# Pairing the maxima and score rounds of an attention step, with one duplicated mask matmul

**Profile.** One profiled execution on the slowest core, in us unless ns is written; L12 is line 12 of the kernel. 1 busy time (PEld: TensorE's weight loads), 2 busy tenths in 40 slices (PEclk: granted clock), 3 DMA queues, 4 the chain that ended last, 5 costly groups with the idle time before them and its releaser, 6 DMA issues.

```text
span 2573.9 us, 58100 instructions
## 1 busy us (share of the span) xinstructions
PE 2215.4 (86%) x19238; PEld 1632.5 (63%) x19238; DVE 1766.6 (69%) x5065; ACT 1318.2 (51%) x2156; POOL 722.0 (28%) x735
## 2 busy tenths in 40 slices
PE   3999999999899499999559999999999984999991
PEld 2555555555555399999535555555555544999991
DVE  4467677777776577777655677777677766777773
ACT  1455555555554356666314555555555553666660
POOL 0001111111111346666510111111111113666664
PEclk9999999999998599999759999999999996999995
DMA  3000000000000167776610000000000004677667
GB/s 92 2 7 14 10 14 12 11 13 10 14 14 11 55 226 233 230 227 229 185 43 3 11 10 13 10 14 13 10 13 10 15 15 132 233 232 231 226 227 204
DMA packets 127770, 210.63 MB, mean 82 GB/s; under 512 B 16599, under 2 KB 98136, under 8 KB 127320
## 3 DMA queue, kind: packets, MB, share of 16 engines
q1 hardware_dynamic: 110040, 172.74, 21.0%
q0 software_dynamic: 17408, 35.95, 4.1%
q10 hardware_dynamic: 256, 1.07, 0.2%
HBM read 167.49 MB, written 42.24 MB: 81 GB/s over the span
## 4 chain that ended last, share of the span: by engine, by line
PE 38%; DVE 22%; issue 21%; POOL 13%; DMA 2%; DVEq 1%; SPq 1%; ACT 1%; POOLq 0%; ACTq 0%
POOL y_by_token L561 9%; DVE negmax L939 7%; PE ps_scores L1300 5%; PE ps_scores L1333 4%; PE ps_scores L1305 4%; POOL probs L556 3%; DVE negmax L937 3%; PE ps_scores L1350 3%; PE ps_scores L1335 2%; PE ps_work L1290 2%; PE ps_scores L1309 2%; PE ps_work L1242 2%; PE ps_o L1371 1%; PE ps_scores L1262 1%; PE ps_scores L1352 1%
## 5 line engine op out<-in xcount | busy, mean ns | idle before, releaser
L532 POOL DMA_INDIRECT x_by_slot<-rows,slot_now x256 | 247.2, 966 | 1491.3 <-DVE rows L1087 1429.1
L637 ACT ACTIVATE probs<-ps_scores 128x1536 f32<-128x1536 f32 x256 | 372.0, 1453 | 84.9 <-PE ps_scores L1352 84.3
L561 POOL DMA_INDIRECT y_by_token<-probs,y_row x288 | 338.8, 1176 | 164.6 <-POOL probs L556 117.2
L601 ACT ACTIVATE gelu<-ps_scores,w 128x256 f32<-128x256 f32 x576 | 242.0, 471 | 245.5 <-PE ps_scores L1176 244.4
L836 DVE SCALAR_TENSOR_TENSOR probs<-ps_scores,w,gelu 128x256 f32<-128x256 f32 x576 | 252.3, 479 | 154.1 <-ACT gelu L601 154.0
L937 DVE TENSOR_REDUCE negmax<-ps_scores 128x4 f32<-128x512 f32 x256 | 177.1, 692 | 258.3 <-PE ps_scores L1335 258.2
L1174 PE MATMUL ps_scores<-moe_hi 128*128 128x256 f32 x1152 | 350.5, 304 | 4.0 <-DVE moe_lo L859 4.0
L1176 PE MATMUL ps_scores<-moe_hi,moe_lo 128*128 128x256 f32 x1152 | 326.5, 283 | 0.0
L1175 PE MATMUL ps_scores<-moe_lo,moe_hi 128*128 128x256 f32 x1152 | 326.2, 283 | 0.0
L939 DVE TENSOR_REDUCE negmax<-ps_scores 128x4 f32<-128x1024 f32 x256 | 310.9, 1215 | 0.0
L1185 PE MATMUL ps_scores<-w,probs 128*128 128x128 f32 x2304 | 304.5, 275 | 2.0 <-DVE probs L836 2.0
(11 more groups left out here) (205 smaller groups left out, 4582.6 us busy)
## 6 DMA issues: line engine op xcount, KB each, us to landing
w<-in_experts SPq DMA_DIRECT2D x144, 836.0 KB, 4.3
x_slots<-x_by_slot SPq DMA_DIRECT2D x144, 130.0 KB, 4.3
w<-y_by_token SPq DMA_DIRECT2D x64, 256.0 KB, 3.8
y_by_token<-probs,y_row POOLq DMA_INDIRECT x288, 3.2
q_stack<-negmaxT SPq DMA_DIRECT2D x256, 8.0 KB
x_by_slot<-rows,slot_now POOLq DMA_INDIRECT x256, 2.3
out<-x SPq DMA_DIRECT2D x4, 1024.0 KB, 9.7
x_by_slot<-in_no_rows ACTq DMA_DIRECT2D x8, 130.0 KB, 3.4
```

The costliest lines, as they stand in the source:

```text
L532: pool.indirect_dma_start(out=x_by_slot, in_=rows[:, par, j, c, :], in_offset=None, out_offset=bass.IndirectOffsetOnAxis(ap=slot_now[:, pa ...
L561: pool.indirect_dma_start(out=y_by_token, in_=y[:, par, s_, :], in_offset=None, out_offset=bass.IndirectOffsetOnAxis(ap=y_row[:, par, s_:s ...
L637: nc.scalar.activation(probs[:, u % 2, :], scores, ACT.Exp).then_inc(a.exp, 1)
```

**Starting point.**

| quantity | value |
|---|---|
| measured time, median of 3 | 2578.18 us |
| the profiled execution's own time | 2576.92 us |
| its span | 2573.9 us |
| busy over the span: PE, DVE, ACT, POOL | 86%, 69%, 51%, 28% |
| a stretch of 740 us in the first attention stage: PE, DVE, ACT, POOL busy | 674.04, 522.23, 403.57, 104.30 us |
| the same in the second attention stage: PE, DVE, ACT, POOL busy | 682.08, 512.86, 403.60, 99.84 us |
| exponential instructions in those two stretches (4 for each step) | 120 and 121 |
| output and bias round of one step on PE | starts at 504.31 us, the next round at 505.94 us |
| a stacking round of one step on PE (4 for each step) | starts at 507.66 us, its last matmul at 508.12 us |

**Computes.**

```python
x = x + attn_a(layernorm(x))   # 16 heads of 8, causal; query mixed per head, biases on q, k, v, out
x = x + moe(layernorm(x))      # 8 experts, top 2, hidden 512, gated: gelu(x wg + b) * (x w1 + b)
x = x + attn_b(layernorm(x))   # 16 heads of 8, causal with a window of 128 keys, no biases
x = x + moe(layernorm(x))      # the same experts again

# attention, per head h:
scores = q_h @ k_h.T * 8 ** -0.5 + mask
attn = softmax(scores)         # exact row maximum, then exp, then divide by the sum
out = attn @ v_h ; y = concat(out) @ Wo.T (+ bo)
# routing: softmax(x @ router.T), the two largest kept, each token sent to its two experts
```

**Patch.**

- A step has four evenly spaced slots. Each begins with `pair_round`, which issues one maxima round and one score round together, their products interleaved over four 32-row strips. The maxima of rounds 0 and 1 are made for batch b+2, those of rounds 2 and 3 for batch b+1. In slots 0 and 1 the narrow mask of the scores is written twice; the second write puts the same values there again.
- q and k are laid out so that each stacking matmul reads one 32-row strip. There are two stacking rounds instead of four, and ScalarE copies all of their results (before, VectorE copied those of k). `q_stack`, `k_stack` and `xnT` are kept for four batches instead of two.
- The high and low parts of q and k are made by VectorE from a copy in SBUF that ScalarE leaves there.
- The output bias is added by one bf16 matmul for both tiles instead of two float32 ones. ScalarE copies y to SBUF and GpSimd adds it to x; before, VectorE added it from PSUM.
- The square root of the routing's layer norm moves from ScalarE, where it needed two table loads, to a power on GpSimd.
- Logits and counts share one bank with the stacked k and the transposed maxima, and ScalarE copies them out for VectorE.
- The two halves of the head transposes and of their normalisation are one round. The main loop has four batches to a turn.

The core of the diff:

```diff
+                def add_to_x(b):
+
+                    pool.wait_ge(a.y, b + 1)
+                    pool.sem_inc(s_turns, 1)
+                    pair = bass.ds(2 * b, QT)
+                    pool.tensor_tensor(x[:, pair, :], x[:, pair, :], y_att[:], ALU.add).then_inc(a.x, 1)
+
+                def root(r):
+
+                    pool.wait_ge(e.var, VAR_STEPS * r + VAR_STEPS - 1)
+                    pool.tensor_tensor(root_now[:], var[:], minus_half[:], ALU.pow).then_inc(e.var, 1)
+
+                def step(b, i, k):
+
+                    if live(b - 2):
+                        add_to_x(b - 2)
+                        if e:
+                            root(b - 2)
+                    if e and live(b - 5):
+                        for j in range(QT):
+                            scatter(b - 5, i, (k - 5) % 2, j)
...
+                def copy_stacks(n, i, k):
+                    act.wait_ge(a.stack_ps, 2 * n + i + 1)
+                    nc.scalar.activation(qk_stack[:, k, :, 2 * i + 1, :], ps_k, ACT.Identity,
+                                         bias=ones_rows[:, 0:1]).then_inc(a.stack, 1)
+                    nc.scalar.activation(qk_stack[:, k, :, 2 * i, :], ps_work[:], ACT.Identity,
+                                         bias=ones_rows[:, 0:1]).then_inc(a.stack, 1)
...
-                def route_root(r):
-                    act.wait_ge(e.var, VAR_STEPS * r + VAR_STEPS - 1)
-                    nc.scalar.activation(dev[:], var[:], ACT.Sqrt).then_inc(e.var, 1)
-                    nc.scalar.activation(table_col[:], zero_col[:], ACT.Exp)
+                def copy_y(b):
+                    act.wait_ge(a.y_ps, b + 1)
+                    if later(b):
+                        act.wait_ge(a.x, b)
+                    nc.scalar.copy(y_att[:], ps_work[:, 1, :].rearrange("p (t d) -> p t d", t=QT)
+                                   ).then_inc(a.y, 1)
...
+                def step(b, k):
+
+
+                    if live(b - 2):
+                        copy_oT(b - 2)
+                    if live(b):
+                        exp(b, 0)
+                    if live(b + 2):
+                        copy_stacks(b + 2, 0, (k + 2) % SPAN)
+
+                    if live(b - 1):
+                        copy_pv(b - 1)
+                    if live(b - 2):
+                        copy_y(b - 2)
+                    if live(b):
+                        exp(b, 1)
+                    if live(b + 2):
+                        copy_stacks(b + 2, 1, (k + 2) % SPAN)
+
+                    if live(b + 4):
+                        copy_xnT(b + 4, k)
+                    if live(b):
+                        exp(b, 2)
+                    if live(b + 1):
+                        copy_negmaxT(b + 1)
+                    if e and (live(b - 3) or live(b - 4)):
+                        copy_lc(b)
+                    if live(b + 3):
+                        copy_qk(b + 3)
+
+                    if live(b + 1):
+                        copy_v(b + 1, (k + 1) % 2)
                     if e and live(b - 3):
                         route_exp(b - 3)
                     if live(b):
-                        exp(b, 0)
-                    if live(m_):
-                        copy_xnT(m_, par)
-                    if live(b - 1):
-                        copy_pv(b - 1, 1)
-                    if live(b):
-                        exp(b, 1)
-                    if live(m_):
-                        split_hi(m_)
-                    if e and live(b - 2):
-                        route_root(b - 2)
-                    if live(n):
-                        copy_v(n, 1 - par)
-                    if live(b):
-                        exp(b, 2)
-                        copy_pv(b, 0)
-                    if live(n):
-                        copy_negmaxT(n)
-                    if live(b - 1):
-                        copy_oT(b - 1)
+                        exp(b, 3)
...
+                def bank_0_free(b, slot):
+
+
+                    if slot == 0 and live(b + 1):
+                        pe.wait_ge(a.max, 8 * b + 13)
+                    if slot == 1 and live(b + 1):
+                        pe.wait_ge(a.max, 8 * b + 15)
+                    if slot == 2 and live(b + 2):
+                        pe.wait_ge(a.max, 8 * b + 17)
+                    elif slot == 2 and live(b + 1):
+                        pe.wait_ge(a.max, 8 * b + 15)
+                    if slot == 3 and live(b + 2):
+                        pe.wait_ge(a.max, 8 * b + 19)
+                    bank_0_read(b, slot)
+
+                def bank_0_read(b, slot):
+
+
+                    if slot == 0 and e and live(b - 3):
+                        pe.wait_ge(e.xnT, b - 2)
+                    if slot == 1 and live(b + 2):
+                        pe.wait_ge(a.stack, 4 * b + 9)
+                    if slot == 2 and live(b + 2):
+                        pe.wait_ge(a.stack, 4 * b + 11)
+                    if slot == 3 and live(b + 1):
+                        pe.wait_ge(a.negmaxT, b + 2)
+                    if slot == 3 and e and (live(b - 3) or live(b - 4)):
+                        pe.wait_ge(e.lc, b - 2)
...
-                def stack_round(n, r, free):
-
-                    if r == 0:
-                        pe.wait_ge(*free)
-                        pe.wait_ge(a.qk_lo, n + 1)
-                    elif r == 1:
-                        if live(n - 1):
-                            pe.wait_ge(a.max, 4 * n)
-                        if e and live(n - 4):
-                            pe.wait_ge(e.xnT, n - 3)
-                    else:
-                        pe.wait_ge(a.k_stack if r % 2 else a.q_stack, 2 * n + 1)
-                    ps = ps_k if r % 2 else ps_work
-                    for i in range(2):
-                        g = 2 * (r // 2) + i
-                        mm(ps[:, i, :], sel[:, 2 * (r % 2), g, :], qk_hi[:, r % 2, :], start=True, stop=False)
-                        last = mm(ps[:, i, :], sel[:, 2 * (r % 2) + 1, g, :], qk_lo[:, r % 2, :],
-                                  start=False, stop=True)
+                def stack_round(n, i, free):
+
+                    wait(free)
+                    pe.wait_ge(a.qk_split, 2 * n + 2)
+                    bank_0_free(n - 2, i)
+                    for what in range(2):
+                        for kind, part in enumerate((qk_hi, qk_lo)):
+                            for odd, ps in enumerate((ps_work, ps_k)):
+                                g = 2 * i + odd
+                                strip = slice(g * ROWS, (g + 1) * ROWS)
+                                last = mm(ps[:, what, :], sel[strip, 2 * what + kind, g, :], part[strip, what, :],
+                                          start=(kind == 0), stop=(kind == 1))
                     last.then_inc(a.stack_ps, 1)
-                    return a.q_stack, 2 * n + r // 2 + 1
+                    return a.stack, 4 * n + 2 * i + 2
...
                 def y_round(b, free):
-                    pe.wait_ge(*free)
+                    wait(free)
+                    pe.wait_ge(a.oT, b + 1)
+                    if t == "a":
+                        mm(ps_work[:, 1, :].rearrange("p (j d) -> p j d", j=QT), all_ones[:],
+                           bo_parts[:].unsqueeze(1).to_broadcast([P, QT, D]), start=True, stop=False,
+                           skip_group_check=True)
                     for j in range(QT):
-                        last = mm(ps_work[:, 1, j * P:(j + 1) * P], oT[:, j * P:(j + 1) * P], wo_t[:], start=True,
-                                  stop=t != "a")
-                        if t == "a":
-                            last = mm(ps_work[:, 1, j * P:(j + 1) * P], ones_row[:], bo[:], start=False, stop=True)
+                        last = mm(ps_work[:, 1, j * P:(j + 1) * P], oT[:, j * P:(j + 1) * P], wo_t[:],
+                                  start=t != "a", stop=True, skip_group_check=True)
                     last.then_inc(a.y_ps, 1)
-                    return a.x, b + 1
-
-                def mask(ps, diagonal, both, side):
-
+                    return a.y, b + 1
...
+                def mask_near(ps, diagonal):
 
                     mm(ps[:, 0, :].rearrange("p (j c) -> p j c", j=G), ident_bf[:],
                        diagonal.unsqueeze(1).to_broadcast([P, G, P]), start=True, stop=False, skip_group_check=True)
+
+                def mask_wide(ps, diagonal, both, side):
...
+                def pair_round(b, u, k):
+
+
+                    n, r, kn = (b + 1, u ^ 2, (k + 1) % SPAN) if u < 2 else (b + 2, u ^ 2, (k + 2) % SPAN)
+                    maxima, scores = ps_scores[1], ps_scores[0]
+                    if live(n):
+                        if r == 0:
+                            pe.wait_ge(a.stack, 4 * n + 4)
+                        if r or later(n):
+                            pe.wait_ge(a.max, 8 * n + 2 * r)
+                        mask_wide(maxima, causal[:], window, 1)
+                    if live(b):
+                        if u == 0:
```

(136 more changed lines are left out.)

432 lines of the change are left out of this document (165 added, 267 removed).

**Predicted.** TensorE was taken to bound the attention stages, with slots then set by a chain through ScalarE. Saving 4.2 x 64 = 270 us, less some 10 us per stage for fill and drain, gave about 2310, stated as 2300 us (2220 to 2395).

**Effect.** Faster: a run takes 5.4% less time than it did.

The kernel after takes 2440.35 us (median of 4 runs, 2432.33 to 2442.93) against 2578.18 us, a ratio of 0.946 (95% interval 0.943 to 0.949). It is faster by 138 us, which is half of what was forecast (2300 us), and 45 us above the range. The profiled execution's span is 2438.9 us. Where runs of one kernel lie over 1.5% apart, differences are taken from its faster runs.

What follows compares the result with a forecast made beforehand.

Steps and rivals of the forecast that it cites:

- Which engine bounds: Attention stages: TensorE bounds, busy 674 of 740 us, savings all on the path; VectorE, about 16 of 20.5, does not.
- a chain through ScalarE: Attention slot: pair, small matmul, ScalarE copy, 1.45 us exponential, stack copies, then narrow maxima mask; 4.5 to 5.4 us.
- What a pair costs: TensorE, one maxima and one score round together: 1.85 us against 2.44, so 2.4 us less a step.
- The length of a step: Attention stages: four slots of 4.5 to 5.4 us, about 20.5 us a step, down from 24.7.
- the saving of 4.2 us for each of 64 steps: Both attention stages: 4.2 x 64 = 270 us saved, all on the path.
- The sum: Whole kernel: 270 us saved, some 10 us given back per attention stage, about 2310, stated as 2300 us.
- 10 at each of two stages: Attention stages: the deeper pipeline gives back some 10 us at the fill and drain of each.
- The TensorE terms: Per step: pairs 2.4 minus 0.4 for masks, stacking 1.1, bias 0.8 (first stage only), transposes 0.5; 4 to 4.4 us.
- The second mask: Attention step on TensorE: the two masks written again cost 0.4 us, taken off the pairs' saving.
- The way to a slower kernel that I named: Shared bank, single work buffer, GpSimd additions: slots wait for ScalarE, 6.5 us each, step 26, about 2660 us; slower 0.04.

**Why the direction was right and the size was not.**

**The main cause of the gain.** The kernel went from 2578.2 to 2440.4 us because the products of a maxima round and of a score round, in four strips of the array, run at the same time, and most of what TensorE saves by it shortens the step. With the two blocks of products kept apart by a mask of all 128 rows, nothing added, the kernel took 2629.1 us by its faster runs, 189 us more than the kernel after and 51 more than the kernel before; a pair in the second stage then took 2.83 us and not 2.07. What the other parts of the change gave was not measured one by one. As an estimate from these runs: 138 us gained, less 189 for the overlap, plus 91 that the loops cost and 35 that the second mask costs, leaves some 75 us for all of them together.

**Which engine bounds: mostly right.** I had said that TensorE's savings are all on the path, that a slot is set by a chain through ScalarE, and that VectorE, at some 16 of 20.5 us, doesn't bound. With the blocks kept apart, the four pairs of a step took 3.05 us more and the step 2.18, at the full clock: not all, but most is on the path. With all loops written out, a step of 19.28 us had 16.5 us of TensorE's work, 1.5 of waits for ScalarE's copies, and 1.3 of waits for VectorE's maxima, which the chain didn't hold.

**What a pair costs: too dear by a little.** I took 1.85 us for a pair with single masks in place of 2.44, because I read the spacing of 0.06 us between products as near the closest they can start. That reading was wrong. The first four products of a pair start within 0.01 us, the others two at a time, one for maxima and one for scores, some 0.06 us apart. All 16 take 0.67 us, where the eight of a round took 0.69. A pair took 1.64 us in the first stage, and 2.07 in the second, where two rounds took 2.83. So a pair saved 0.80 and 0.76 us, and I had put 0.59. The spacing before fits a strip being busy: products in one strip still start 0.11 to 0.12 us apart.

The Trainium skill, in "TensorE: Matmul & The Clock Gate", "Part 3: Packing small matmuls — row/col tiling", tells that small matmuls in different 32x32 tiles of the array run concurrently. By that section, the trace agrees: the first four products of a pair, each in a 32-row strip of its own, start at 153.25 and 153.26 us.

**The length of a step: near, where no loop turns.** I had worked out slots of 4.5 to 5.4 us and a step of 20.5 us. A step at the full clock took 19.2 us in the first stage and 20.9 in the second. With all loops written out the steps averaged 20.2 and 21.05 us. This is close in part by luck: in the first stage TensorE saved more than I had put, and a clock of 0.93, where the kernel before had 0.97, took some of it back.

**The step that failed: the saving of 4.2 us for each of 64 steps.** I had multiplied as if every step cost the same. Twenty of the 32 steps of a stage run in a loop, five passes of four steps with four jumps back between them. The change had doubled its body from two batches to four, and I put the price of that at nothing. In the kernel after, TensorE stood still for 2.8 to 3.3 us and again for some 2.3 us at each jump back (a turn, below) in the first stage, and for 2.8 to 3.4 us in the second, 34 us in all. The clock was lower too: 0.85 between 250 and 700 us, where it was 0.97 before the change. With TensorE's loop alone written out the kernel took 2392.1 us, and VectorE paused for 3.0 to 3.3 us at each of eight turns; with the loops of TensorE, VectorE, ScalarE and GpSimd written out it took 2349.0 us, had none of these pauses, and a clock of 0.93 in that stretch. That is 91 us, the largest part of the 140 us that were missing. In the second stage the low clock stood right behind the pauses; in the first, two of three low stretches in a turn did not, and what in the loops brought them about stays open.

The Trainium skill, in "Runtime: NRT & Kernel Launch", "Instruction fetch mechanics", says that each engine holds a small window of its instructions, 2048 for TensorE and 512 for most others, fetched in blocks of 256 in sequence, and that a taken branch to a target outside the window stalls for a fetch. The trace agrees in kind: when eight masks left a turn of some 810 matmuls and as many weight loads, TensorE's pause in the second stage went, and the first instruction queue carried 96 packets instead of 133. Reading the new loop body against that section would have put this pause among the rivals ahead of the run.

**The sum: 28 to 42 us too low.** By my own terms, 2578 less 270 and plus 10 at each of two stages is 2328, and I wrote 2310 and then 2300. The TensorE terms add up to 4.4 us in the first stage but to 3.6 in the second, as the bias is in the first alone; with these the sum is 2342. The kernel with all loops written out, the second masks kept, took 2349.0 us. So of the 140 us that were missing, 91 are the loops, 42 are slips in adding up, and 7 are left. That so little is left is in part luck, as single terms were off in both directions.

**The second mask: the sign right, the size small.** I had put 0.4 us a step on it, 26 us in all, as a cost on the path. Writing the mask once, with all loops written out, took 35 us off (2349.0 to 2313.8 us).

**The way to a slower kernel that I named** (every slot waits for ScalarE behind its exponential, a step of 26 us) did not come about: with all loops written out, TensorE's waits stayed at 0.15 to 0.99 us each, 2.8 us in a step. The longest, before the pair of the third slot, is for the copies of the stacked q and k.

**What to carry to other kernels.**

When a change makes a loop body longer, look first for idle time of several microseconds once a turn that is put down to "issue", and write the loop out once to see what it costs. A few instructions can decide whether a loop pays it: eight matmuls of some 810 did here. Writing out one engine's loop may give only a part (48 of 91 us here), as the next engine's pause then shows. Products of few rows gained here by being in four different strips with no matmul of all rows between them; the order inside the block didn't matter. Work put on the bounding engine needn't lengthen the step in full: of 3.05 us, 2.2 did here. A term that multiplies a saving by all steps should say what a turn of the loop costs.

**What the runs showed of the hardware that I had not expected.**

- Matmuls in free strips overtook matmuls issued ahead of them: with eight maxima products ahead in the program, the first score product started 0.02 us after the first of them and 0.43 us ahead of the last.
- A loop that had become longer paused its engine about 3 us at a turn, on TensorE (2.8 to 3.4 us) and on VectorE (3.0 to 3.3 us) alike; in the first stage TensorE had a second pause of 2.3 us two mask groups later. Eight matmuls fewer in a turn ended the second pause of the first stage and the pause of the second.
- A pause at a turn of the second stage cost more than its own length: the step with it took 28.6 us and the others 21.1, with 3.1 us of pause and some 10 us at the lower clock behind it.
- In the first stage the loops also had stretches of some 10 us at the lower clock that no pause preceded, the first of them in the loop's first turn; with all loops written out the clock between 250 and 700 us rose from 0.85 to 0.93.
